# Second-order and third-order feature crossing on eight cores: native float32 G in quarters of the array, group 0 picked on TensorE, new engine orders

### What is the reference?

```python
# x: (2048, 39, 16) float32; W0: (39, 39, 128); W1: (39, 128, 128)
x0 = xk = x
outs = []
for W in (W0, W1):
    xk = jnp.einsum('bid,bjd,ijh->bhd', x0, xk, W)
    outs.append(xk)
return jnp.sum(jnp.concatenate(outs, axis=1), axis=-1)      # (2048, 256)
```

### What does the change do?

Group 0's five gathered operands are no longer loaded. A stack of the 39 fields (twice, 78 rows) and a 0/1 table in uint8 are loaded, and five fp32r matmuls pick the operands into PSUM. W0 comes in three contiguous pieces, summed on GpSimd. G is plain float32 without a split: `x1t` and `xbd` are float32, each of 16 matmuls of a group works on 32 rows (a quarter of the array) and writes 80 columns, the four quarters of the rows into four banks; VectorE evacuates two banks, ScalarE two. `xbd` has three slots and is written directly from DRAM, and `xdr`, `xdhl` and their splits are gone. `xl` has one buffer, sources of loads are contiguous in DRAM, every engine has a new written order, and matmuls on zeros are put in at the start and ahead of group 1.

```diff
-W1_IN_STEP = {NG - 6: (0,), NG - 5: (1,), NG - 4: (2, 3), NG - 3: (4, 5)}
+W1_IN_STEP = {NG - 4: (0, 1, 2), NG - 3: (3, 4, 5)}
-EARLY = GB * (NG - 2)
+EARLY = ((0, 2, GB * (NG - 2)), (2, 4, GB * (NG - 1)))
-WARM = 6
+WARM = 8
+BRIDGE = 4
+FILL = 5
...
-        pg = ps("pg", [P, 2, GC])
-        xl = ps("xl", [P, 2, GC])
+        pg = ps("pg", [P, 4, GC])
+        xl = ps("xl", [P, GC])
...
             def blocks(g):
-                sp.wait_ge(xd_low, g + 1)
...
                 for b in range(0, BQ, 2):
                     rows = slice(D * b, D * b + 2 * D)
-                    sp.dma_start(xbd[rows, s, b:b + 2, :, :, :].rearrange("p b q s i -> p (b q s i)").bitcast(F32),
-                                 xdhl[rows, s, :, :, :, :].rearrange("p b q s i -> p (b q s i)").bitcast(F32))\
-                      .then_inc(xbd_in[s], 16)
+                    sp.dma_start(xbd[rows, g % XB, b % BH:b % BH + 2, :, :].rearrange("p b q i -> p (b q i)"),
+                                 xd[g][rows].rearrange("p b q i -> p (b q i)")).then_inc(xbd_in[g % XB], 16)
-            load_x(0, 0)
-            load_x(0, 1)
-            load_w0(0)
-            load_x(0, 2)
-            load_x(0, 3)
-            load_w0(1)
+            sp.dma_start(xst[:, :], xstack).then_inc(stack_in, 16)
+            sp.dma_start(pick8[:, :, :], pick).then_inc(pick_in, 16)
+            for k in range(W0_PARTS):
+                load_w0(k)
+            load_pair(0)
+            load_w0_full(0)
             load_x(1, 0)
...
-                for k in range(2):
-                    q = 2 * p + k
-                    o = g_bank(g, p)[:, k, 0:BQ * MI].rearrange("p (b i) -> p b i", b=BQ)
-                    xh, xlo = xbd[:, s, :, q, 0, :], xbd[:, s, :, q, 1, :]
-                    nc.tensor.matmul(o, x1th[:, s, q, :], xh, start=True, stop=False)
-                    nc.tensor.matmul(o, x1th[:, s, q, :], xlo, start=False, stop=False)
-                    nc.tensor.matmul(o, x1tl[:, s, q, :], xh, start=False, stop=True).then_inc(g_done, 1)
+            def g_group(g):
+                pe.wait_ge(x1t_ready, g + 1)
+                pe.wait_ge(xbd_in[g % XB], (BQ // 2) * in_slot(g, XB))
...
+                elif g:
+                    pe.wait_ge(g_out, g)
+                    pe.wait_ge(g_out_dve, g)
                 for q in range(NQ):
+                    for bank in BANKS:
+                        rows = slice(FOURTH * bank, FOURTH * (bank + 1))
+                        pair = slice(bank % 2 * BH // 2, (bank % 2 + 1) * BH // 2)
+                        o = g_bank(g, bank)[:, BH // 2 * MI * q:BH // 2 * MI * (q + 1)]
+                        last = nc.tensor.matmul(o.rearrange("p (b i) -> p b i", i=MI), x1t[rows, g % 2, q, :],
+                                                xbd[rows, g % XB, pair, q, :], start=True, stop=True)
+                    last.then_inc(g_done, 1)
+            pe.wait_ge(zero_warm, 1)
             for _ in range(WARM):
-                nc.tensor.matmul(acc[:, :], zeros[:, 0:H], zeros[:, 0:GC], start=True, stop=True)
+                nc.tensor.matmul(acc[:, :], zeros[:, 0:H], zeros[:, :], start=True, stop=True)
+            pe.wait_ge(picks_ready, 1)
+            pe.wait_ge(stack_ready, 1)
+            for k in range(OPERANDS):
+                nc.tensor.matmul(picked_at[k], picks[:, k, :], xs[:, :], start=True, stop=True).then_inc(picked, 1)
+            for _ in range(FILL):
+                nc.tensor.matmul(pg[:, BANK_D, :], zeros[:, 0:H], zeros[:, :], start=True, stop=True)
             for g in range(NG):
+                if g == 1:
+                    for _ in range(BRIDGE):
+                        nc.tensor.matmul(pg[:, BANK_B, :], zeros[:, 0:H], zeros[:, :], start=True, stop=True)
                 if g >= 2:
-                    g_pair(g - 2, 0)
-                main(g, 0)
...
+                    g_group(g - 2)
...
-            def turned_high(g):
+            def turned_out(g):
...
-                nc.scalar.activation(x1th[:, g % 2, :, :], turn[:, :].rearrange("p (q h) -> p q h", h=H), COPY)\
-                  .then_inc(x1t_high, 1)
+                nc.scalar.activation(x1t[:, g % 2, :, :], turn_at(g).rearrange("p (q h) -> p q h", h=H), COPY)\
+                  .then_inc(x1t_ready, 1)
-            def evacuate(g, p):
-                act.wait_ge(g_done, NQ * g + 2 * p + 2)
-                nc.scalar.activation(g_rows(g, p), g_quarters(g, p), COPY).then_inc(g_out, 1)
+            def evacuate(g, first, end):
+                act.wait_ge(g_done, NQ * (g + 1))
+                nc.scalar.activation(g_rows(g, first, end), g_lanes(g, first, end), COPY).then_inc(g_out, 1)
...
         @block.vector
+            def first_product(t):
...
+                nc.vector.tensor_tensor(f0[:, t, :], picked_at[k], xo[:, 0, 0, :], ALU.mult).then_inc(prod_dve, 1)
-            def turned_low(g):
...
-            def w0_add(k):
...
-            def xd_split(g):
...
-            def evacuate(g):
+            def evacuate(g, first, end):
                 dve.wait_ge(g_done, NQ * (g + 1))
-                nc.vector.tensor_copy(g_rows(g, 1), g_quarters(g, 1)).then_inc(g_out_dve, 1)
+                nc.vector.tensor_copy(g_rows(g, first, end), g_lanes(g, first, end)).then_inc(g_out_dve, 1)
...
         @block.gpsimd
+            def w0_add(k):
+                pool.wait_ge(w0_in[k], 16)
+                nc.gpsimd.tensor_tensor(w0st[:, k, 0, :], w0st[:, k, 0, :], w0st[:, k, 1, :], ALU.add)\
+                  .then_inc(w0_sum[k], 1)
...
-            def xd_split(g):
...
```

More of the change, by code:

```diff
@@ L9 @@
 F32R = mybir.dt.float32r
+U8 = mybir.dt.uint8
 ALU = mybir.AluOpType
@@ L192, in build @@
         w0fa, w0fb = (w1s[:, (NT + 1) * GC // H + 2 * k:(NT + 1) * GC // H + 2 * (k + 1), :] for k in range(2))
+        picked_at = [xl[:, :], pg[:, 0, :], pg[:, 1, :], pg[:, 2, :], fp[:, 0, :]]
+        pick_in = sem("pick_in")
+        stack_in = sem("stack_in")
+        picks_ready = sem("picks_ready")
+        stack_high = sem("stack_high")
+        stack_ready = sem("stack_ready")
+        picked = sem("picked")
+        unpacked = sem("unpacked")
         ident_in = sem("ident_in")
-        w0_in = [sem("w0_in0"), sem("w0_in1")]
-        w0_sum = [sem("w0_sum0"), sem("w0_sum1")]
+        w0_in = [sem(f"w0_in{k}") for k in range(W0_PARTS)]
+        w0_sum = [sem(f"w0_sum{k}") for k in range(W0_PARTS)]
         w0_full_in = [sem("w0_full_in0"), sem("w0_full_in1")]
@@ L199, in build @@
         w0_high = sem("w0_high")
-        w0_ready = [sem(f"w0_ready{k}") for k in range(len(W0_PARTS) + 1)]
+        w0_ready = [sem(f"w0_ready{k}") for k in range(W0_PARTS + 1)]
+        zero_warm = sem("zero_warm")
         zero_dve = sem("zero_dve")
@@ L209, in build @@
         sq_ready = sem("sq_ready")
[L210 to L213, removed]
+        xbd_in = [sem(f"xbd_in{s}") for s in range(XB)]
         prod_dve = sem("prod_dve")
@@ L293, in g_unit, with turn_at, g_bank, g_lanes @@
             return gr[:, start + first:start + end, :], *(part[:, first:end, :] for part in g_split(c))
[L295 to L304, removed]
+        def turn_at(g):
+            return fp[:, 0, :] if g == NG - 1 else pg[:, BANK_A, :]
+        def g_bank(g, bank):
+            if g == NG - 1:
+                return (xl[:, :], fp[:, 1, :], fp[:, 0, :], pg[:, BANK_A, :])[bank]
+            return pg[:, bank, :]
+        def g_lanes(g, first, end):
+            if g == NG - 1:
+                return g_bank(g, first)[:, 0:BQ * MI].rearrange("p (n i) -> p i n", n=BQ)
+            return pg[:, first:end, 0:BQ * MI].rearrange("p k (n i) -> p i k n", n=BQ)
+        def g_rows(g, first, end):
+            rows = gr[:, :, GB * g + BQ * first:GB * g + BQ * end]
+            return rows if g == NG - 1 else rows.rearrange("p i (k n) -> p i k n", n=BQ)
         def wait_g(eng):
-            eng.wait_ge(g_out, 2 * NG - 2)
-            eng.wait_ge(g_out_dve, 2)
+            eng.wait_ge(g_out, NG + 1)
+            eng.wait_ge(g_out_dve, NG + 1)
         block = ctx.enter_context(nc.Block())
@@ L315, in load_x @@
             def load_x(g, u):
-                sp.dma_start(xo[:, g % XD, PARTS[u], :], xop[g][:, PARTS[u], :]).then_inc(x_in[u][g % XD], 16)
+                first, end = PARTS[u].start, PARTS[u].stop
+                part = xop[g - 1][P * GC * first:P * GC * end].rearrange("(p k n) -> p k n", p=P, n=GC)
+                sp.dma_start(xo[:, g % XD, PARTS[u], :], part).then_inc(x_in[u][g % XD], 16)
             def load_pair(pn):
                 sp.dma_start(xp[:, pn % 2, :], xpairs[pn]).then_inc(xp_in[pn % 2], 16)
-            def load_xd(g):
-                sp.dma_start(xdr[:, g % XD, :, :, :], xd[g]).then_inc(xd_in[g % XD], 16)
@@ L339, in blocks @@
+                piece = w1[P * H * rows.start:P * H * rows.stop].rearrange("(p i h) -> p i h", p=P, h=H)
+                sp.dma_start(w1s[:, rows, :], piece).then_inc(w1_in, 16)
             def blocks(g):
-                sp.wait_ge(xd_low, g + 1)
-                if g < 2:
```

(288 more changed lines are left out.)

312 lines of the change are left out of this document (136 added, 176 removed).

### What did one profiled run look like?

How to read it: one execution, slowest core, us unless ns; L and a number is a source line. 1 busy time by engine, 2 the same in 40 slices (tenths; PEclk the granted TensorE clock), 3 DMA queues, 4 the chain that set the end, 5 groups by cost and what they waited for, 6 DMA issues and landing times.

```text
span 100.2 us, 1371 instructions; the slowest of 8 cores (97.0 to 100.2 us)
## 1 busy us (share of the span) xinstructions
PE 82.3 (82%) x400; PEld 61.8 (62%) x400; DVE 72.5 (72%) x101; ACT 69.9 (70%) x110; POOL 51.9 (52%) x47
## 2 busy tenths in 40 slices
PE   0569539979979497999990998899999889999990
PEld 0423024328646466777760875677888778999980
DVE  4445639969999888897984886689649666969810
ACT  5201037556894899999919979999999968687501
POOL 7105505699892967956990993992840550000000
PEclk9999999999999999999999999999999999999999
DMA  1989999999997999579999999997403101000001
GB/s 15 283 187 209 251 318 264 301 351 269 240 190 240 251 328 300 161 146 256 329 232 365 350 218 370 368 220 214 101 0 96 35 0 52 0 7 0 0 0 52
DMA packets 9799, 18.96 MB, mean 189 GB/s; under 512 B 1472, under 2 KB 3392, under 8 KB 9792
## 3 DMA queue, kind: packets, MB, share of 16 engines
q1 hardware_dynamic: 9792, 18.88, 68.2%
HBM read 15.99 MB, written 0.26 MB: 162 GB/s over the span
## 4 chain that ended last, share of the span: by engine, by line
PE 34%; DMA 24%; SPq 20%; ACT 9%; POOL 5%; issue 4%; DVE 1%; ACTq 0%; POOLq 0%
DMA xo<-xop_dram 24%; SPq L316 9%; SPq L354 7%; PE acc L556 4%; PE acc L555 4%; PE acc L554 4%; PE acc L446 4%; PE acc L448 3%; PE acc L447 3%; ACT gr L617 3%; PE pg L482 2%; POOL xdhl L858 2%; PE turn L460 2%; POOL fl L852 2%; ACT fh L578 2%
## 5 line engine op out<-in xcount | busy, mean ns | idle before, releaser
L846 POOL TENSOR_TENSOR fs<-xo 128x512 f32<-128x512 f32 x14 | 18.0, 1289 | 13.1 <-DMA xo<-xop_dram 10.8
L446 PE MATMUL acc<-fh,w0h 128*128 128x512 f32 x42 | 17.4, 414 | 1.0 <-ACT x L604 0.9
L852 POOL TENSOR_TENSOR fl<-fs,fh 128x512 fp32r<-128x512 f32 x14 | 18.0, 1291 | 0.0
L617 ACT ACTIVATE gr<-pg 128x640 f32<-128x640 f32 x13 | 17.3, 1334 | 0.0
L727 DVE TENSOR_TENSOR fl<-fp,fh 128x512 fp32r<-128x512 f32 x21 | 14.4, 686 | 3.5 <-ACT fh L578 3.2
L448 PE MATMUL acc<-fl,w0h 128*128 128x512 f32 x42 | 16.5, 393 | 0.0
L447 PE MATMUL acc<-fh,w0l 128*128 128x512 f32 x42 | 16.5, 392 | 0.0
L578 ACT ACTIVATE fh<-fp 128x512 fp32r<-128x512 f32 x21 | 12.9, 616 | 3.2 <-DVE fp L721 3.2
L721 DVE TENSOR_TENSOR fp<-xl,xo 128x512 f32<-128x512 f32 x21 | 14.1, 691 | 1.3 <-DMA xo<-xop_dram 1.0
L482 PE MATMUL pg<-xbd,x1th 128*128 128x320 f32 x26 | 9.0, 347 | 6.2 <-ACT gr L617 5.5
L439 PE MATMUL acc<-w1s,gr 128*128 128x512 f32 x12 | 10.3, 1021 | 3.8 <-DVE gr L746 3.8
(11 more groups left out here) (78 smaller groups left out, 176.0 us busy)
## 6 DMA issues: line engine op xcount, KB each, us to landing
xo<-xop_dram SPq DMA_DIRECT2D x24, 256.0 KB, 7.4
xo<-xop_dram SPq DMA_DIRECT2D x8, 512.0 KB, 7.6
xbd<-xdhl SPq DMA_DIRECT2D x32, 80.0 KB, 4.6
w1s<-w_dram SPq DMA_DIRECT2D x5, 448.0 KB, 8.2
xdr<-xd_dram SPq DMA_DIRECT2D x8, 160.0 KB, 8.0
xp<-xpairs_dram SPq DMA_DIRECT2D x4, 128.0 KB, 8.8
gr<-w0a_dram SPq DMA_DIRECT2D x1, 256.0 KB, 7.8
gr<-w0b_dram SPq DMA_DIRECT2D x1, 256.0 KB, 9.5
```

Source lines behind the costliest of these rows:

```text
L446: nc.tensor.matmul(acc[:, :], w0h[:, t, :], fh[:, s, t, :], start=t == MAIN[0], stop=False)
L617: nc.scalar.activation(g_rows(g, p), g_quarters(g, p), COPY).then_inc(g_out, 1)
L846: nc.gpsimd.tensor_tensor(f_at(g, t), xo[:, g % XD, i, :], xo[:, g % XD, j, :], ALU.mult)\
L852: nc.gpsimd.tensor_tensor(fl[:, g % 2, t, :], f_at(g, t), fh[:, g % 2, t, :], ALU.subtract)\
```

### What were the times without the change?

| What | Value |
|---|---|
| Median of 3 runs | 101.22 us (100.73 to 101.84) |
| Span of the profiled execution, slowest core | 100.2 us (all cores 97.0 to 100.2) |
| PE busy | 82.3 us, 82% |
| DVE / ACT / POOL busy | 72.5 / 69.9 / 51.9 us |
| DMA moved | 18.96 MB, 189 GB/s over the span |
| DMA share and rate from 20 to 30 us | 1.01, 265 GB/s |
| Chain that ended last | PE 34%, DMA (loads of xo) 24%, sync queue 20%, ACT 9% |

### What was expected?

The prediction took group 0's wait for W0, then ScalarE at 7.5 us a group at least, as the bounds. From 101.2 us it subtracted 7 (start), 2 (middle) and 1.5 (end): 90.7 us, range 86.5 to 96.5.

### What happened to the run time?

| | before | after |
|---|---|---|
| Median, fastest and slowest of 4 runs | 101.37 us (100.73 to 101.84) | 86.01 us (85.32 to 86.17) |
| Span of the profiled execution, slowest core | 100.2 us | 84.3 us |
| Data moved | 18.96 MB | 15.27 MB |

In some runs the cores of a die had a lower granted clock and took longer; the ratios leave these runs out.

The account below looks back on a forecast made before the run.

Parts of the forecast that it names:

- ScalarE as the pace of the middle: Groups 1 to 7: ScalarE sheds one 1.33 us evacuation, keeps about twelve operations near 0.62 us, at least 7.5 us a group.
- the floor: Groups 1 to 7: the least a group was said to cost ScalarE, 7.5 us.
- VectorE, put at some 7.4 us: Groups 1 to 7: VectorE loses two splits and gains an evacuation, some 7.4 us a group.
- the 19 main matmuls: Groups 1 to 7: TensorE's main part, 19 matmuls at a pace of 0.23, 4.4 us a group.
- the middle: Groups 1 to 7, until about 77.1 us before: seven at 7.5 us with some idle, 2 us gained from the pace.
- The start: Group 0: W0 in three early pieces and a small stack for five gathered operands, some 7 us earlier.
- the forecast 15: End of the start: group 1 begins near 15 us, group 0's last eight float32 instructions (6.3 us) beginning near 8.
- The end: Last G and second layer, 23 us before: last G drops a split and some matmul time, about 1.5 us.
- Loads no longer pace the middle: Groups 1 to 7: with 14 us of transfers gone at 265 GB/s, loads pace only the first groups.
- the 3.9 forecast: Data moved: 2.6 MB of copies into the diagonal and 1.3 MB of group 0's operands go, 3.9 MB.
- The strongest other way: G's quarter matmuls don't overlap: 4.3 us for 16, TensorE 9.2 us a group, 104 us; slower by over 1%: 0.09.

### Why was the prediction right in its sign and wrong in its size?

**The main cause: groups 2 to 7 became bound by TensorE, at 6.2 us each in place of 8.2.** That is 12.4 us of the 15.9 between the two traces. TensorE had 6.6 us without work in that stretch before and 0.6 after, and 6.4 us less to do. With G issued twice, which takes TensorE 0.90 us more per group, the new kernel took 92.3 us and not 86.0, its groups came 0.84 us further apart, and TensorE was busy for 41.4 of 41.5 us of them, so TensorE is what paces it. Three parts are measured against the new pace. With evacuations that write with a step again it took 90.0 us (4.0 more). With 2.6 MB of transfers put back, cores at the full clock took 87.2 us or more, where the change has 84.3 at most. And G itself fell from 1.94 us of TensorE per group to 1.06: issued twice it takes 1.96, as long as in the old kernel, and that cost 6.3 us. Those three need not add up.

**No single part made it.** In the old kernel the cheap evacuation alone gave 1.2 us, a quarter of the bytes in the copies nothing that can be told from zero, both 2.6, the missing low halves of the splits about 1.25, and loads ahead of the copies cost 1.7. Each freed engine or queue ran into the next wait. What the four banks, the third slot and the written orders give each was not tried; that part stays open.

**The step that failed: ScalarE as the pace of the middle, "a group costs it 7.5 us at least".** The prediction took about twelve operations near 0.62 us as ScalarE's work in a group of the new kernel. In groups 2 to 7 ScalarE had 65 operations, 10.8 a group, whose lengths add up to 6.6 us; and since they overlap in the trace, it was busy for 33.7 of 36.9 us, 5.6 a group:

```profile
43.36 0.60 ACT L619 ACTIVATE fh<-fp 128x512 fp32r<-128x512 f32 x1 [0.16 <-DVE fp L825]
43.87 0.60 ACT L645 ACTIVATE x<-acc 128x512 f32<-128x512 f32 x1
44.37 0.59 ACT L619 ACTIVATE fh<-xl 128x512 fp32r<-128x512 f32 x1
```

Operations of 0.60 us start 0.5 apart. The evacuation among them, which the prediction knew at 1.33 us, takes 0.70, because its access pattern was turned so that it writes neighbours; the turn stands in `g_lanes` and `g_rows`, which the prediction did not price. This alone does not explain the miss: with the slow evacuations put back the groups took 6.5 us each, still below the floor. VectorE, put at some 7.4 us, was oversized in the same way; it was busy for 34.9 us of the six groups, 5.8 each. What paced instead was TensorE, of which the prediction had summed only the 19 main matmuls, 4.4 us; with G at 1.06 and the transposes at 0.36 that is 5.8 of the 6.2. The prediction gave the middle 2 us; it gave 10.9, group 1's loss included.

**The start was mis-sized: 7 us forecast, 4.5 measured.** The last eight of group 0's float32 instructions were forecast to begin near 8 us and to take 6.3; they began at 11.1 and took 3.5, at a pitch of 0.43 us. Two misses cancelled, and group 0's matmuls ended at 15.7 us where it was 21.6, close to the forecast 15, which was luck. But the prediction left out VectorE's 3.79 us on the low halves of W0 and what ScalarE waits for behind it; group 1 began at 17.8 us and not near 15. The matmuls on zeros, which the prediction didn't price, are worth about half a microsecond, if anything: without them the kernel took 86.5 us, with overlapping intervals.

**The end was mis-sized: 1.5 us forecast, 0.4 measured.** From the last `x1` to the first split matmul of the second layer it was 8.2 us and is 6.7, as forecast. But the split matmuls then take longer: to the final copy it is 12.9 us where it was 11.9. ScalarE now splits the last two chunks of W1 between those of G, and TensorE waits where it had none of over 0.1 us. First ScalarE in the kernel after:

```profile
71.66 0.61 ACT L673 ACTIVATE w1xh<-w1s 128x512 fp32r<-128x512 f32 x1
...
76.00 0.62 ACT L673 ACTIVATE w1xh<-w1s 128x512 fp32r<-128x512 f32 x1
```

and TensorE:

```profile
75.50 0.36 PE L585 MATMUL acc<-fh 128*128 128x256 f32 x1 [0.58 <-DVE fl L864]
```

That this order costs the microsecond was not tried by itself.

**What held.** Loads no longer pace the middle: no engine of the kernel after waits in groups 2 to 7 for a load of `xo`, where GpSimd had waited 5.5 us for them and ScalarE 3.6. The data moved fell by 3.7 MB, near the 3.9 forecast. The strongest other way, quarter matmuls that don't overlap, did not come: sixteen take 1.06 us, where one after another at the 0.27 us of a float32 matmul of 64 columns they would take 4.3. The Trainium skill (TensorEngine Tiling (Array Packing), "Theoretical Speedup") gives a speedup of up to four where the small dimension is at most 32; this trace agrees with it.

### What carries over to other kernels?

To size a change that removes work on several engines, count each engine's operations in a group, find the spacing of their starts in the trace, not the mean duration, and take the largest sum of a group, TensorE's with all its parts among them, as the new pace; then check that every part of the change that touches a price, access patterns above all, is in that sum. Where several engines and queues stand close behind one another, a part taken out alone tells little: here four single parts gave the old kernel 1.25 us or less, or cost time, while the turned evacuation undone in the new one cost 4.0, G at its old length 6.3 and the transfers put back about 3 at least. Leaving out the matmuls on zeros cost half a microsecond, not clear of the noise. An evacuation that stores with a step at each element is worth turning round and measuring, even if the read from PSUM then has the step.

### What did the runs show of the hardware that was not expected?

An evacuation of 640 columns from PSUM to SBUF takes ScalarE 1.33 us when it writes with a step of 1 KB at each element and reads in order, and 0.70 when it writes runs of neighbours and reads with a step of 160 bytes; VectorE takes 1.30 and 0.82. For ScalarE the old and the new kernel agree on it, each with the order as the only change (1.33 and 0.71 us, 1.33 and 0.70). The Trainium skill (Vector Engine (DVE) Microarchitecture Reference, "Measured stream behaviour on trn2") has 1.71 ns per column for a destination that hops 4 KiB at every element against 1.054 in order, and free hops between runs of two or more adjacent words, in SBUF. VectorE's 2.0 and 1.3 ns per column here, with PSUM as the source, agree in direction.

TensorE's float32 instructions of 512 columns came mostly every 0.85 us in group 0 of the old kernel's slowest core (14.25 to 19.5 us, after 2.7 us of waiting) and every 0.43 in the new one, the factor between its two levels of 1.2 and 2.4 GHz. The windows give a granted clock of 1.00 there in both, but the trace's records of that clock begin only at 19.5 us in the old kernel, where the pitch changes, and at 5.9 in the new one; the 1.00 ahead of them is no record. The level cost the old kernel little: on core 7 of its trace, whose records have the high level from 12.4 us, the eight took 3.7 us and not 6.3, and yet `x1` of group 0 was copied at 20.9 us where the slowest core did at 21.7.

Without the matmuls on zeros the records of the new kernel's slowest core show the lower level after 1.4 us of waiting ahead of group 1, in the last three numbers of these windows (granted clock, share and rate of transfers):

```profile
16.00:18.00 2.00, 0.00 (x0) 0.00 (x0) 0.91 0.97 296
18.00:20.00 2.00, 0.00 (x0) 0.00 (x0) 0.50 1.06 287
20.00:22.00 2.00, 0.00 (x0) 0.00 (x0) 0.74 1.08 304
```

The whole kernel was half a microsecond slower, not clear of the noise, so the lower level cost little.
